# The router's second part ahead of the first act, and batch 1's routed results summed on GpSimd instead of VectorE

## The diff under test

Five things. (1) In pass 0 both parts of half 0's router stand ahead of the first act on VectorE; `places` for half 0 goes one step up on TensorE. (2) The splits of the routed weights go to every second step (ScalarE 2, 4, 6, 8; VectorE 3, 5, 7, 9), and parts of the lists and of half 1's router go a step later. (3) ScalarE runs a small Silu at its start. (4) For batch 1 (chunks 2 and 3) both ranks of results are weighed on ScalarE, one after the other, and added into x on GpSimd; the low part of batch 1's queries is made on GpSimd too; the norm pieces stand later in the ring. (5) SyncE issues the load of the first rows of maxima ahead of its waits on batch 1's stores.

```diff
+def weigh_both_act(K, c):
+    e = K.nc.scalar
+    e.wait_ge(K.RS["w"], 2)
+    e.wait_ge(K.y_ld[c], 32)
+    for r in range(2):
+        for t in range(TPC):
+            y = K.yc[c][:, r, t, :]
+            ins = e.activation(y, y, ACT.Copy, scale=K.w[:, r, c * TPC + t:c * TPC + t + 1])
+        ins.then_inc(K.ranked, 1)
+
+def add_both_pool(K, c):
+    e, x = K.nc.gpsimd, K.x[:, c * TPC:(c + 1) * TPC, :]
+    e.wait_ge(K.FF[0]["yev"], shared_done(0, c))
+    for r in range(2):
+        e.wait_ge(K.ranked, 2 * (c - 2) + r + 1)
+        if r == 1:
+            e.wait_ge(K.FF[0]["mix"], 2 * c + 1)
+        e.tensor_tensor(x, x, K.yc[c][:, r, :, :], ALU.add).then_inc(K.FF[0]["mix"], 1)
+
+def q_rest_pool(K, c):
+    e, u = K.nc.gpsimd, c % 2
+    e.wait_ge(K.A["qh"], c + 1)
+    e.tensor_tensor(K.q_l[:, u, :], K.q_f[:, u, :], K.q_h[:, u, :].bitcast(F32), ALU.subtract)\
+     .then_inc(K.A["ql"], 1)
...
 def start_act(K):
+    e.wait_ge(K.consts, 5)
+    e.activation(K.r_t[:, 0:TPC], K.half_neg[:, :], ACT.Silu)
...
-SECOND_PE = {11: (("n_tr", 2),), 15: (("n_tr", 3), ("q", 2)), 20: (("q", 3),), 21: (("v", 2),), 23: (("v", 3),)}
-SECOND_DVE = {7: (("mix", 2), ("n_stats", 2)), 9: (("mix", 3), ("n_stats", 3)), 11: (("n_lo", 2),), 17: (("n_lo", 3),),
-              20: (("q_lo", 2),), 24: (("q_lo", 3),)}
+SECOND_PE = {19: (("n_tr", 2),), 24: (("n_tr", 3), ("q", 2)), 29: (("q", 3),), 30: (("v", 2),), 32: (("v", 3),)}
+SECOND_DVE = {13: (("n_stats", 2),), 16: (("n_stats", 3),), 20: (("n_lo", 2),), 26: (("n_lo", 3),)}
...
 def attn_sp(K):
+    rows_load(K, 0, 0, 0, RING_PROLOGUE.index(("mrow", 0, 0)))
     for c in range(NCH // 2, NCH):
         e.wait_ge(K.k_st[c], 16 * 3)
         e.wait_ge(K.q_st[c], 16 * 3)
-    rows_load(K, 0, 0, 0, RING_PROLOGUE.index(("mrow", 0, 0)))
...
-FRONT_PE = {9: (("places", 1),), ...
+FRONT_PE = {10: (("places", 1),), ...
-BEHIND_ACT = [{**{k: (("weights", m),) for k, m in enumerate(ROUTED_WEIGHTS)},
+BEHIND_ACT = [{**{2 * k + 2: (("weights", m),) for k, m in enumerate(ROUTED_WEIGHTS)},
-FRONT_DVE = {0: (("router", (0, 0)),), 1: (("places", 0),), 4: (("segments", 0),), 5: (("lists", (0, 0)), ... ("lists", (0, 3))),
-             6: (("router", (1, 0)),), 7: (("router", (1, 1)),), ...
+FRONT_DVE = {0: (("router", (0, 0)), ("router", (0, 1))), 1: (("places", 0),), 4: (("segments", 0),),
+             5: (("lists", (0, 0)), ("lists", (0, 1))), 6: (("lists", (0, 2)), ("lists", (0, 3))),
+             7: (("router", (1, 0)),), 8: (("router", (1, 1)),), ...
-BEHIND_DVE = [{0: (("query", 0),), **{k + 1: (("weights_lo", m),) for k, m in enumerate(ROUTED_WEIGHTS)}, ...
+BEHIND_DVE = [{0: (("query", 0),), **{2 * k + 3: (("weights_lo", m),) for k, m in enumerate(ROUTED_WEIGHTS)}, ...
-BETWEEN_PE = [{0: (("tr0", 2),), 1: (("places", 0), ("tr0", 3)), ...
+BETWEEN_PE = [{0: (("tr0", 2), ("places", 0)), 1: (("tr0", 3),), ...
-BETWEEN_DVE = [{0: (("router", (0, 1)), ("lo0", 2)), 1: (("lo0", 3),)}, ...
+BETWEEN_DVE = [{0: (("lo0", 2),), 1: (("lo0", 3),)}, ...
...
         def _(e):                                   # ScalarE
             results_load(K, e, 0, 1, (0, 1))
-            weigh_act(K, 0, 2)
-            weigh_act(K, 0, 3)
+            weigh_both_act(K, 2)
+            weigh_both_act(K, 3)
...
         def _(e):                                   # GpSimd
             v_bias_pool(K, 1)
+            add_both_pool(K, 2)
+            add_both_pool(K, 3)
             norm_rstd_pool(K, 1, 2)
             norm_rstd_pool(K, 1, 3)
             outputs_pool(K)
+            q_rest_pool(K, 2)
+            q_rest_pool(K, 3)
             v_bias_pool(K, 2)
             v_bias_pool(K, 3)
```

More of the change, by code:

```diff
@@ L445, in place_memory @@
     K.padded, K.blank, K.cleared, K.padded0 = sem("padded"), sem("blank"), sem("cleared"), sem("act_padded")
-    K.wiped = sem("wiped")
+    K.wiped, K.ranked = sem("wiped"), sem("ranked")
     K.NS = [{n: sem(f"n{k}_{n}") for n in
@@ L2034 @@
                          ("segments", 0), ("lists", (0, 0)), ("lists", (0, 1)), ("lists", (0, 2)), ("lists", (0, 3)))}
-FRONT_PE = {9: (("places", 1),), 44: (("n_tr", 0),), 45: (("q", 0),), 47: (("n_tr", 1),), 48: (("q", 1),),
+FRONT_PE = {10: (("places", 1),), 44: (("n_tr", 0),), 45: (("q", 0),), 47: (("n_tr", 1),), 48: (("q", 1),),
             50: (("v", 0),), 51: (("v", 1),)}
 BETWEEN_ACT = [{0: (("hi0", 2),), 1: (("hi0", 3),), 45: (("q", 0),), 48: (("q", 1),)}, {}]
-BEHIND_ACT = [{**{k: (("weights", m),) for k, m in enumerate(ROUTED_WEIGHTS)},
+BEHIND_ACT = [{**{2 * k + 2: (("weights", m),) for k, m in enumerate(ROUTED_WEIGHTS)},
                20: (("tanh", 0),), 39: (("weigh", 0),), 41: (("weigh", 1),), 42: (("n_z", 0),), 43: (("n_hi", 0),), 44: (("n_z", 1),),
@@ L2041 @@
               {2: (("z", 2),), 3: (("norm_hi", 2), ("norm_hi", 3)), 20: (("tanh", 0),), 39: (("weigh", 0),), 41: (("weigh", 1),), 52: (("results", 1),)}]
-FRONT_DVE = {0: (("router", (0, 0)),), 1: (("places", 0),), 4: (("segments", 0),), 5: (("lists", (0, 0)), ("lists", (0, 1)), ("lists", (0, 2)), ("lists", (0, 3))),
-             6: (("router", (1, 0)),), 7: (("router", (1, 1)),), 10: (("places", 1),), 14: (("segments", 1),),
+FRONT_DVE = {0: (("router", (0, 0)), ("router", (0, 1))), 1: (("places", 0),), 4: (("segments", 0),),
+             5: (("lists", (0, 0)), ("lists", (0, 1))), 6: (("lists", (0, 2)), ("lists", (0, 3))),
+             7: (("router", (1, 0)),), 8: (("router", (1, 1)),), 10: (("places", 1),), 14: (("segments", 1),),
              15: (("lists", (1, 0)),), 16: (("lists", (1, 1)),), 17: (("lists", (1, 2)),), 18: (("lists", (1, 3)),)}
-BEHIND_DVE = [{0: (("query", 0),), **{k + 1: (("weights_lo", m),) for k, m in enumerate(ROUTED_WEIGHTS)}, 19: (("small", 0),), 22: (("weights", 0),), 39: (("mix", 0),), 40: (("n_stats", 0),), 41: (("mix", 1),), 42: (("n_stats", 1),), 43: (("n_lo", 0),),
+BEHIND_DVE = [{0: (("query", 0),), **{2 * k + 3: (("weights_lo", m),) for k, m in enumerate(ROUTED_WEIGHTS)}, 19: (("small", 0),), 22: (("weights", 0),), 39: (("mix", 0),), 40: (("n_stats", 0),), 41: (("mix", 1),), 42: (("n_stats", 1),), 43: (("n_lo", 0),),
               45: (("q_lo", 0),), 46: (("n_lo", 1),), 48: (("q_lo", 1),)},
@@ L2052 @@
 TAIL_PE = {2: (("proj", 2), ("proj", 3)), 4: (("norm_tr", 2), ("norm_tr", 3))}
-BETWEEN_PE = [{0: (("tr0", 2),), 1: (("places", 0), ("tr0", 3)), 3: (("logits0", 2),), 4: (("logits0", 3),)}, {1: (("proj_tr", 2), ("proj_tr", 3)), 4: (("logits", 2), ("logits", 3)), 6: (("places", 1),)}]
-BETWEEN_DVE = [{0: (("router", (0, 1)), ("lo0", 2)), 1: (("lo0", 3),)}, {4: (("router", (1, 0)),), 6: (("places", 1),)}]
+BETWEEN_PE = [{0: (("tr0", 2), ("places", 0)), 1: (("tr0", 3),), 3: (("logits0", 2),), 4: (("logits0", 3),)}, {1: (("proj_tr", 2), ("proj_tr", 3)), 4: (("logits", 2), ("logits", 3)), 6: (("places", 1),)}]
+BETWEEN_DVE = [{0: (("lo0", 2),), 1: (("lo0", 3),)}, {4: (("router", (1, 0)),), 6: (("places", 1),)}]
 TAIL_ACT = {0: (("gather", 2), ("gather", 3), ("proj", 2), ("proj", 3))}
```

## The computation

```python
def _L0_ffn_ref(x, sg, su, sd, rg, ru, rd, wr, rb):      # 7 routed experts, top 2, hidden 352
    shared_out = _expert(x, sg, su, sd)                  # silu(h @ g.T) * (h @ u.T), then d
    logits = x @ wr.T + rb
    probs = jax.nn.softmax(logits, axis=-1)
    scores, idx = jax.lax.top_k(probs, TOP_K)
    scores = scores / scores.sum(axis=-1, keepdims=True)
    w = jnp.sum(scores[..., None] * jax.nn.one_hot(idx, E_ROUTED, dtype=x.dtype), axis=-2)
    out = shared_out
    for e in range(E_ROUTED):
        out = out + w[..., e:e + 1] * _expert(x, rg[e], ru[e], rd[e])
    return out

x = L0_attn_hidden_states
x = x + 0.5 * _L0_ffn_ref(_layernorm(x), ...)
x = x + _L0_attn_ref(_layernorm(x), ...)   # q = (xn @ w_q + q_b) @ w_k.T + k_b, keys are xn itself
x = x + 0.5 * _L0_ffn_ref(_layernorm(x), ...)
```

## Where the time went without the edit

| | us |
|---|---|
| three runs | 567.66 median, 567.47 to 569.71 |
| profiled execution, its own time | 567.21 |
| its span in the profile | 565.1 |
| PE busy | 514.9 (91%) |
| DVE busy | 389.9 (69%) |
| ACT busy | 320.2 (57%) |
| POOL busy | 253.0 (45%) |

### Its profile

One profiled execution on the slowest core, in us unless ns is written; L12 is line 12 of the kernel. 1 busy time (PEld: TensorE's weight loads), 2 busy tenths in 40 slices (PEclk: granted clock), 3 DMA queues, 4 the chain that ended last, 5 costly groups with the idle time before them and its releaser, 6 DMA issues.

```text
span 565.1 us, 11326 instructions
## 1 busy us (share of the span) xinstructions
PE 514.9 (91%) x3566; PEld 403.6 (71%) x3566; DVE 389.9 (69%) x1021; ACT 320.2 (57%) x674; POOL 253.0 (45%) x383
## 2 busy tenths in 40 slices
PE   1989699999958699999999999999999989899995
PEld 1788699998926365656565666665746889899994
DVE  3496465476388987978889798888554775445744
ACT  3554254467525176767667676677776444344643
POOL 7167788766334412111121203030318888854540
PEclk9999899999998999999999999999999999899999
DMA  8921534135834481405050505020001031441414
GB/s 271 300 54 54 137 87 115 47 104 142 257 105 143 124 184 28 150 3 174 2 176 2 177 1 177 0 103 2 3 1 34 30 91 44 110 106 47 123 43 116
DMA packets 41384, 54.63 MB, mean 97 GB/s; under 512 B 6065, under 2 KB 32177, under 8 KB 40561
## 3 DMA queue, kind: packets, MB, share of 16 engines
q1 hardware_dynamic: 32528, 42.70, 26.5%
q0 software_dynamic: 4480, 9.25, 5.1%
q10 hardware_dynamic: 4320, 1.98, 1.4%
HBM read 34.03 MB, written 28.00 MB: 110 GB/s over the span
## 4 chain that ended last, share of the span: by engine, by line
PE 70%; POOL 9%; DVE 7%; DMA 6%; issue 5%; ACT 2%; SPq 0%; ACTq 0%; DVEq 0%; POOLq 0%
PE psum L1607 12%; PE psum L1564 11%; PE psum L1636 11%; PE psum L925 8%; PE psum L891 4%; POOL z_rows L1135 4%; PE psum L911 4%; PE psum L892 4%; PE psum L893 4%; PE psum L1567 2%; DMA yc<-y_rows 2%; DVE mxp L1717 2%; PE psum L1592 1%; POOL idle L1145 1%; DMA y_rows<-ys,to_row 1%
## 5 line engine op out<-in xcount | busy, mean ns | idle before, releaser
L1717 DVE TENSOR_REDUCE mxp<-psum 128x1 f32<-128x512 f32 (+3 forms) x304 | 178.9, 653 | 30.6 <-PE psum L1564 30.3
L1776 ACT ACTIVATE probs<-psum 128x512 f32<-128x512 f32 (+1 forms) x304 | 154.9, 578 | 43.8 <-PE psum L1607 41.4
L1607 PE MATMUL psum<-queries,keys 128*128 128x512 f32 (+3 forms) x384 | 122.5, 381 | 2.0 <-DMA queries<-m_rows 1.6
L1823 POOL TENSOR_SCALAR_AFFINE_SELECT probs<-probs 128x512 f32<-128x512 f32 x64 | 40.2, 637 | 177.7 <-ACT probs L1776 177.4
L1564 PE MATMUL psum<-keys,queries 128*128 128x512 f32 (+1 forms) x304 | 114.6, 410 | 2.5 <-DVE mxp L1717 1.7
L992 ACT ACTIVATE silu<-psum 128x352 f32<-128x352 f32 x107 | 49.6, 464 | 97.5 <-PE psum L893 97.3
L1035 DVE TENSOR_TENSOR act<-silu,psum 128x352 f32<-128x352 f32 x107 | 55.5, 519 | 70.1 <-ACT silu L992 69.1
L1158 POOL DMA_INDIRECT y_rows<-ys,to_row x76 | 74.7, 982 | 55.1 <-DVE ys L1071 32.2
L925 PE MATMUL psum<-wall_f,at 128*128 (+1 forms) x648 | 91.6, 278 | 2.2 <-DVE x L1073 2.2
L1607 PEld LDWEIGHTS psum<-queries,keys 128*128 128x128 f32 x384 | 66.7, 190 | 27.9 <-ACT probs L1776 12.6
L925 PEld LDWEIGHTS psum<-wall_f,at 128*128 128x128 f32 x648 | 81.9, 194 | 3.0 <-ACT at L1000 2.7
(11 more groups left out here) (235 smaller groups left out, 711.7 us busy)
## 6 DMA issues: line engine op xcount, KB each, us to landing
z_rows<-q_stack SPq DMA_DIRECT2D x12, 682.5 KB, 5.6
keys<-k_stack SPq DMA_DIRECT2D x32, 128.0 KB, 6.3
queries<-q_stack SPq DMA_DIRECT2D x8, 512.0 KB, 6.1
zg_early<-z_rows SPq DMA_DIRECT2D x44, 65.0 KB, 1.8
yc<-y_rows SPq DMA_DIRECT2D x10, 256.0 KB, 3.6
zg_late<-z_rows SPq DMA_DIRECT2D x32, 65.0 KB, 1.9
k_stack<-zt_h SPq DMA_DIRECT2D x8, 256.0 KB, 3.3
q_stack<-q_h SPq DMA_DIRECT2D x8, 256.0 KB, 3.1
```

What stands on the lines that cost most here:

```text
L1607: ins = e.matmul(slot(K, u, d, n)[:, m * (q1 - q0):(m + 1) * (q1 - q0)], K.keys[v][:, j, kt * P:(kt + 1) * P], K.queries[v][:, q0:q1], sta ...
L1717: e.tensor_reduce(K.mxp[:, heads[0]:heads[-1] + 1, i, which], scores, AX.X, ALU.max).then_inc(K.A["taken"], 1)
L1776: e.activation(probs_of(K, product)[:, heads[0]:heads[-1] + 1, :], src, ACT.Exp, scale=SCALE).then_inc(K.A["ex"], 1)
```

## Forecast, written ahead of the run

VectorE was taken to set the pace while the first maxima are drained, TensorE from the attention loop on. 567.7 - 2.3 - 5.0 + 0.5 = 560.9, with some VectorE idle time gone 560.5 us; range 556.5 to 564.5.

## On the chip

New time over old: 0.9966, so close to no change.

| | before | changed |
|---|---|---|
| median, 20 runs each | 567.67 us | 565.48 us |
| lowest to highest | 565.27 to 569.71 | 563.15 to 568.18 |
| ratio, 95% interval | | 0.9966 (0.9953 to 0.9979) |
| profiled execution, its own time | 567.21 us | 567.23 us |
| span in the profile | 565.1 us | 565.2 us |

The change makes the kernel 2.2 us faster, 0.34%; 7.2 us had been forecast. The profiled execution of the changed kernel is one of its longer ones, so the two spans are alike: the traces show where time goes, the medians how much. Where in the kernel the 2.2 us of the medians lie, these two traces do not show.

A forecast was written before the change was run, and what follows sets the result against it.

The forecast's parts named there:

- The front, 2.3 us: Front of pass 0: second router part fills VectorE's 2.51 us gap; scatters, rows and TensorE's wait come 2.3 us earlier.
- TensorE's later work follows: Whole kernel: the front's 2.3 us and the 5.0 us between the passes add, since TensorE's later work follows both.
- work that only changes places: Front of pass 0: the four weight splits only change places; no cost was priced for them.
- Between the passes, 5.0 us off VectorE: While the first maxima are drained: weighted sums, adding and a subtraction leave VectorE, 2.51 us per chunk, 5.0 us in all.
- the 0.5 us for what comes back: Between the passes: new waits of VectorE on GpSimd take back 0.5 us.
- some 4.5 us earlier: TensorE's first wait on the rows of maxima: 5.0 us earlier by this part, with 0.5 us taken back.
- The strongest way to the other side: Between the passes: GpSimd's longer chain holds VectorE's statistics, then row load or first masks, by 7.4 us; 567.8 us, no gain.

The follow-up runs named there:

- front part alone: Only router ahead, splits spread and small Silu, against the kernel before; between the passes as before: 566.50 us against 568.26, ratio 0.9963.
- part between the passes alone: Only batch 1's weighing, sums and query rest, later norm pieces and earlier row load, against the kernel before: 567.27 us against 568.26, ratio 0.9982.
- both edits: Changed kernel with weight splits and half 1's router, places, lists at old steps, bias sums behind the loop's first four groups: 560.90 us against 567.76, ratio 0.9883.

## Afterwards

### Why the prediction missed: the size of what comes back

The change was forecast to take 7.2 us off 567.7; it took 2.2 us off. The direction was right, the size was not, and 565.48 us lies outside the range of 556.5 to 564.5. The main cause: the change made two collisions of its own, late rows for half 1 at the front and GpSimd's bias sums beside two small operations on the critical path, and they took back most of what it gained. With the weight splits put back to their old steps and GpSimd's bias sums moved behind the first groups of the attention loop, the changed kernel took 560.90 us against 567.76 for the kernel before, ratio 0.9883. By the ratios (0.9966 and 0.9883) that gives back 4.7 us of the 5.0 that were missing.

| kernel | ratio to before (95%) |
|---|---|
| changed | 0.9966 (0.9953 to 0.9979) |
| its front part alone | 0.9963 (0.9940 to 0.9986) |
| its part between the passes alone | 0.9982 (0.9961 to 1.0003) |
| changed, weight splits back | 0.9920 (0.9889 to 0.9950) |
| changed, bias sums in the attention loop | 0.9915 (0.9885 to 0.9946) |
| changed, both of these | 0.9883 (0.9864 to 0.9901) |
| before, bias sums in the attention loop | 1.0014 (0.9999 to 1.0029) |

**The front, 2.3 us: too small at its own place, and not carried on.** The step said that with the second router part in VectorE's gap the scatters, the rows and TensorE's wait come 2.3 us earlier. They did: the first scatter by 2.65 us, the first sorted rows by 3.35 us, with the wait of 3.31 us gone. The 0.7 us more came from the spread splits: in the kernel before four of half 0's first five scatters ran beside splits and took 1.49 to 2.30 us, in the changed one only two were held that long. The step that failed is that TensorE's later work follows. TensorE needs the rows of half 1 some 20 us later, and those hang on GpSimd's chain of 32 scatters at 1.26 us each and on half 1's slots, which came at 52.27 us, before at 52.15. They were not earlier, because the last of the spread splits, 1.62 us, now stood ahead of them. In the kernel before these rows had landed only some 0.4 us before TensorE used them, so there was no room to be early. So TensorE ran into a wait of 3.47 us that the kernel before did not have, and then through a stretch at the lower clock level. The prediction waved the splits through as work that only changes places. With them back at their old steps half 1's rows came 1.2 us earlier, the wait was 0.76 us, the clock at that place stayed at 1.00, and the kernel took 563.89 us against 568.26 for the one before. (Half 1's router and half 0's lists went back with the splits; which of them did how much was not tried, nor the small Silu or the earlier row load by themselves.) How much of the front's gain was lost is known from single traces only: by them 0.3 us was left at 84 us with the front part alone, while by its times that kernel was 0.8 to 3.4 us faster than before (95% interval).

**Between the passes, 5.0 us off VectorE: right, but not the path.** The two weighted sums, two additions and two subtractions left VectorE; with nothing in their way it had 4.88 us less to do. The term that was mis-sized is the 0.5 us for what comes back. In the trace of the changed kernel TensorE's first scores came 0.4 us later than before, not some 4.5 us earlier. Three things are seen there. First, 2.06 us: GpSimd's bias sums, 1.26 us each, were pushed from 185.0-190.0 to 189.1-194.1 us, beside the cast and the subtraction of the maxima, which went from 0.18 and 0.19 us to 1.18 and 1.19. Secondly, 1.16 us: TensorE, kept waiting 3.49 us for them in place of 1.49, started the first scores at the lower clock level. Thirdly, more idle time on VectorE: 3.1 us more in the changed kernel, and still 2.1 more with the sums moved and the splits back (4.57 against 2.45 us): it waits for GpSimd's first sums (0.95 us) and, once in the new ring order, for the blocks that TensorE makes behind its wait for the norm (2.24 us). The first is shown: with the bias sums alone moved, the operations took 0.18 and 0.19 us and the kernel took 564.37 us against 568.26, while the same move in the kernel before gave nothing (568.74 against 567.76). The second is seen and not shown to come from the sums: the clock stayed at 1.00 in that trace, but with the front part of the change alone, where the operations were short and the wait 1.48 us, it was at 0.50 too. The third is read from the traces only; no kernel took it away.

**The forecast's total came out with both collisions gone, its terms did not.** That kernel is 6.6 us faster than the one before. By its trace VectorE's ring starts 2.0 us earlier (156.99 against 158.98), near the 2.3 of the front, and from there to the rows of maxima it is 2.8 us shorter (31.28 against 34.04), not 4.5. Another 1.5 us come behind the first scores, where nothing had been priced. That the sum is near 7.2 is in part luck.

The operations on the maxima are in accord with the Trainium skill, "SBUF — State Buffer", section "Who interferes with whom": VectorE and GpSimd share one pair of ports; a VectorE cast in a two-port mode, or an operation with two SBUF inputs beside a GpSimd operation that reads SBUF, contends for it, the second to issue waits until the first has finished, and a reduction on trn2 never contends. The trace agrees: the cast ended at 191.64 and the subtraction at 192.87, each within 0.05 us of the end of a sum that had begun before it, and beside the same sums the reduction of the maxima kept its 0.25 us. That the cast ran in a two-port mode no run here shows by itself.

**The strongest way to the other side** was the closest to the truth: it had GpSimd's longer chain take back 7.4 us. It named the row load and the first masks as the victims. Neither was held by that chain: GpSimd was through with the bias sums at 194.06 and the first mask came at 200.55, 6.15 us after its last work. The victim was a pair of operations of 32 columns that wait for no semaphore of GpSimd, so that no row of waits could name it; the row load came late only because it follows them.

**What a single trace does not settle.** The results of batch 1 began to be loaded 1.36 us later in the profile of the changed kernel (160.09 against 158.73). That is not the change's doing as far as the traces go: with the bias sums moved in the kernel before, it was 159.78, and with the splits back and the sums moved in the changed kernel 156.97. Counted from the end of VectorE's last piece of pass 0 it began 1.3 us later in the changed kernel, 0.0 in the kernel before and 0.3 in that last one. What makes it vary stays open.

### What to carry to other kernels

When work goes from VectorE to GpSimd, price three things: its own time there, what of GpSimd's later work is pushed along, and on which VectorE instructions that work then falls. A pushed operation of 1.26 us can hold a 0.18 us one that is on the path, with no semaphore between them. And when a stage is brought forward, follow its first consumer to the next thing it needs from the same producer: a gain lasts only as far as the whole chain of that producer moves, and a wait of 2 to 3.5 us on TensorE is often charged again in slower matmuls right behind it (1.6 us behind the wait of 3.47 here).

### What the runs showed of the hardware

An operation of VectorE of 0.18 us takes 1.18 us beside GpSimd's sums of 1.26 us, two in a row each time (1.18 and 1.19; 1.19 and 1.20 in another kernel), and 0.18 where no sum runs beside it.

It works the other way too. Timeline of the changed kernel: a weight split on VectorE (two SBUF inputs), and the scatter on GpSimd that began within it. It took 2.24 us in place of 0.96 and ended 0.8 us after the split; the scatter that began within the split of 48.82 took 2.00 us. One that began in the last 0.16 us of a split (44.18, behind the split of 43.09) kept 0.99. The Trainium skill, in the same section of "SBUF — State Buffer", tells of a probe in which VectorE's `tensor_tensor` did not stall a DMA from GpSimd, and infers that the two need different halves of the shared ports. Here the scatter's instruction was stretched, and the measurement decides for these scatters.

```profile
38.91 1.61 DVE L1474 TENSOR_TENSOR wall<-nat_g,wall 128x1408 fp32r<-128x1408 f32 x1
...
39.12 2.24 POOL L1166 DMA_INDIRECT z_rows<-zrow,slots  x1 [0.31 <-issue]
...
41.66 0.95 POOL L1166 DMA_INDIRECT z_rows<-zrow,slots  x1 [0.30 <-issue]
```

TensorE's granted clock fell to 0.50, the lower of its two levels, behind the waits of 3.47 and 3.49 us and stayed at 1.00 behind one of 0.76 us. Behind the wait of 3.47 us it cost 1.6 us (5.84 against 4.28 us for the same rows). In between it went either way. Two waits of 1.19 and 1.01 us near 57 us brought it down to 0.56 in the kernel with the splits back, two of 0.94 and 1.01 us did not with the sums moved as well. A wait of 1.48 or 1.49 us near 190 us left it at 1.00 in three kernels, and in the one with the front part alone it was 0.50 there. It fell behind a wait of 2.22 us in the kernel with both edits. In the second pass, near 485 us, the kernel before fell (0.83 over 10 us) where the changed one, with a wait as long (2.08 and 2.26 us), stayed at 1.00. In the kernel before with the bias sums moved it was down to 0.50 from 190 us on, with no wait of more than 0.8 us in the six us before. So a difference of 1.5 us between two single traces may be nothing but this.
